# Row maxima turned as float32 and parted on the way out of PSUM, normalised rows moved to GpSimd, and three moves between engines in an attention pipeline

## What was changed

Five things are done. The negative maxima stay plain float32: the reductions negate, one more reduction takes the minimum of the first two, and the column pair of four heads is turned as float32, where before VectorE made a float32r high part and a low part first and eight columns were turned. The parting happens behind the turn: ScalarE copies the turned rows to `mT[0]`, VectorE takes PSUM less `mT[0]` to `mT[1]`, and each goes to `QK` by a DMA of its own. The normalised rows `xn` are made by GpSimd behind its power, no longer by VectorE. ScalarE makes all four copies of turned heads; VectorE made the second of them. TensorE turns a pair's values in the first beat of the next step, not in the last beat of the step in which ScalarE reads them.

```diff
--- before.py
+++ after.py
@@ -272,9 +272,8 @@
         ks = sb("ks", [P, NT, 3, RKV], F32R)
         qsT = sb("qsT", [2 * RQ, NT, P], F32R)
         ksT = [sb(f"ksT_{n}", [3 * RKV, NT, P], F32R) for n in range(2)]
-        mx = sb("mx", [P, 4, 2 * HG], F32)
-        nhl = sb("nhl", [P, 2, NT, 2, HG], F32R)
-        mT = sb("mT", [2 * HG, 2, T], F32R)
+        mx = sb("mx", [P, 2, 4, HG], F32)
+        mT = [sb(f"mT_{n}", [HG, 2, T], F32R) for n in range(2)]
         heads_out = sb("heads_out", [P, T], F32)
         inv_sum = sb("inv_sum", [P, NT, HG * 2], F32)
         oT = sb("oT", [P, T], F32)
@@ -549,13 +547,16 @@
 
             load_raw(0)
 
-            def place_maxima(g):
+            def place_maxima(g, part):
 
                 k = UNIT_NO[g, ("n",)]
-                sp.wait_ge(s_bfree[bank_of(k)], freed(k))
-                at_least(sp, s_st, HG * (g - 7))
-                sp.dma_start(QK[KQ:KK, g // PER % 2, 0, heads_of(g), :].bitcast(F32), mT[:, g % 2, :].bitcast(F32))\
-                    .then_inc(s_mrow[g % 2], 16)
+                if part == 0:
+                    sp.wait_ge(s_mhi, g + 1)
+                    at_least(sp, s_st, HG * (g - 7))
+                else:
+                    sp.wait_ge(s_bfree[bank_of(k)], freed(k))
+                sp.dma_start(QK[KQ + part:KQ + part + 1, g // PER % 2, 0, heads_of(g), :].bitcast(F32),
+                             mT[part][:, g % 2, :].bitcast(F32)).then_inc(s_mrow[g % 2], 16)
 
             def store_parts(b):
 
@@ -598,7 +599,8 @@
             for t, s in beats():
                 g = begun(t, s, NEG_AT + 1)
                 if g is not None:
-                    place_maxima(g)
+                    place_maxima(g, 0)
+                    place_maxima(g, 1)
                 if s == 0 and batch_at(t, -5) is not None:
                     store_parts(batch_at(t, -5))
                 if s == 2 and weights_at(t, 4) is not None:
@@ -756,6 +758,13 @@
                 if s == 0 and b is not None:
                     pool.wait_ge(s_var, b + 1)
                     nc.gpsimd.tensor_tensor(rstd[:, :], rstd[:, :], mhalf[:, :], ALU.pow).then_inc(s_rstd, 1)
+                    pool.wait_ge(s_rstd, b + 1)
+                    if b * NT >= TILES - GT:
+                        pool.wait_ge(s_wlo, 2 * NE)
+                    for j in range(NT):
+                        i = b * NT + j
+                        nc.gpsimd.tensor_scalar(xn[:, i, :], xres[:, i, :], mv[:, j, 0:1], rstd[:, j:j + 1],
+                                                ALU.subtract, ALU.mult).then_inc(s_xn, 1)
                 b = batch_at(t, -3)
                 if s == 0 and b is not None:
                     pool.wait_ge(s_ms, b + 1)
@@ -844,8 +853,8 @@
 
                 k = UNIT_NO[g, ("n",)]
                 sc.wait_ge(s_bfill, k + 1)
-                at_least(sc, s_mrow[g % 2], 16 * (g // 2))
-                act_f(mT[:, g % 2, :], B_PS[bank_of(k)][0:2 * HG, 0:T], ACT.Copy).then_inc(s_bfree[bank_of(k)], 1)
+                at_least(sc, s_mrow[g % 2], 32 * (g // 2))
+                act_f(mT[0][:, g % 2, :], B_PS[bank_of(k)][0:HG, 0:T], ACT.Copy).then_inc(s_mhi, 1)
 
             def read_values(g):
 
@@ -898,7 +907,7 @@
                 if s == 0 and group(t - 1):
                     part_heads(t - 1)
                 lag, i = TURN_AT[s]
-                if group(t - lag) and i != 1:
+                if group(t - lag):
                     put_stack(t - lag, i)
                 if s == 2 and group(t) and t % 2:
                     read_values(t)
@@ -1036,16 +1045,6 @@
                 steps.need()
                 V.tensor_scalar(rstd[:, :], mv[:, :, 1], LN_EPS, None, ALU.add).then_inc(s_var, 1)
 
-            def normalised(b):
-
-                i = b * NT
-                dve.wait_ge(s_rstd, b + 1)
-                if i >= TILES - GT:
-                    dve.wait_ge(s_wlo, 2 * NE)
-                for j in range(NT):
-                    V.tensor_scalar(xn[:, i + j, :], xres[:, i + j, :], mv[:, j, 0:1], rstd[:, j:j + 1],
-                                    ALU.subtract, ALU.mult).then_inc(s_xn, 1)
-
             def small_products(b, steps):
 
                 low = banks[1][:, :].rearrange("p (j c) -> p j c", j=NT)
@@ -1091,35 +1090,30 @@
                 V.tensor_tensor(turned[:, :, :, hh:DR], rope_part[:, :, :, 0:hh], sin_t[:, :, :, hh:DR], ALU.mult)\
                     .then_inc(s_turned, 1)
 
-            def put_stack(g, i):
-
-                k = UNIT_NO[g, ("t", i)]
-                dve.wait_ge(s_bfill, k + 1)
-                V.tensor_copy(stacked(g, i), B_PS[bank_of(k)][0:KQ, :].rearrange("p (h t) -> p h t", h=HG))\
-                    .then_inc(s_bfree[bank_of(k)], 1)
-
             def head_max(g, n):
 
                 k = UNIT_NO[g, ("m", n)]
                 dve.wait_ge(s_bfill, k + 1)
-                V.tensor_reduce(mx[:, 0:3, g % 2 * HG + n], B_PS[bank_of(k)][:, 0:3 * P].rearrange("p (a c) -> p a c", a=3),
-                                AX.X, ALU.max).then_inc(s_bfree[bank_of(k)], 1)
+                V.tensor_reduce(mx[:, g % 2, 0:3, n], B_PS[bank_of(k)][:, 0:3 * P].rearrange("p (a c) -> p a c", a=3),
+                                AX.X, ALU.max, negate=True).then_inc(s_bfree[bank_of(k)], 1)
 
             def negative_max(g):
 
-                heads = slice(g % 2 * HG, (g % 2 + 1) * HG)
                 for n in range(HG):
                     k = UNIT_NO[g, ("m", n)]
                     if n == HG - 1 or bank_of(UNIT_NO[g, ("m", n)]) != bank_of(UNIT_NO[g, ("m", HG - 1)]):
                         dve.wait_ge(s_bfree[bank_of(k)], freed(k))
-                V.tensor_tensor(mx[:, 3, heads], mx[:, 0, heads], mx[:, 1, heads], ALU.max).then_inc(c_b, 1)
-                dve.wait_ge(c_b, g + 1)
                 if g >= 2:
                     dve.wait_ge(s_bfill, UNIT_NO[g - 2, ("n",)] + 1)
-                V.tensor_scalar(nhl[:, g % 2, :, 0, :], mx[:, 2:4, heads], -1.0, None, ALU.mult).then_inc(c_n, 1)
-                dve.wait_ge(c_n, g + 1)
-                V.scalar_tensor_tensor(out=nhl[:, g % 2, :, 1, :], in0=mx[:, 2:4, heads], scalar=-1.0,
-                                       in1=nhl[:, g % 2, :, 0, :], op0=ALU.mult, op1=ALU.subtract).then_inc(s_nm, 1)
+                V.tensor_reduce(mx[:, g % 2, 3, :], mx[:, g % 2, 0:2, :].rearrange("p a n -> p n a"), AX.X, ALU.min)\
+                    .then_inc(s_nm, 1)
+
+            def low_max(g):
+
+                k = UNIT_NO[g, ("n",)]
+                dve.wait_ge(s_mhi, g + 1)
+                V.tensor_tensor(mT[1][:, g % 2, :], B_PS[bank_of(k)][0:HG, 0:T], mT[0][:, g % 2, :], ALU.subtract)\
+                    .then_inc(s_bfree[bank_of(k)], 1)
 
             def norm_pair(pair):
 
@@ -1337,11 +1331,11 @@
                 g, n = staged(t, s, MAX_AT)
                 if g is not None:
                     head_max(g, n)
+                g = begun(t, s, NEG_AT + 1)
+                if g is not None:
+                    low_max(g)
                 if s == 1 and group(t):
                     rotate_turned(t)
-                lag, i = TURN_AT[s]
-                if group(t - lag) and i == 1:
-                    put_stack(t - lag, i)
                 if (t, s) == (-7, 3):
                     split_small()
                 if (t, s) == (-6, 1):
@@ -1353,8 +1347,6 @@
                 if (t, s) == (-1, 3):
                     list_constants()
                     dve.wait_ge(s_rope, 16)
-                if s == 1 and batch_at(t, -6) is not None:
-                    normalised(batch_at(t, -6))
                 b = batch_at(t, -6)
                 if s == 3 and b is not None:
                     dve.wait_ge(s_xh, b + 1)
@@ -1531,8 +1523,7 @@
                 pe.wait_ge(s_nm, g + 1)
                 bank_free(k)
                 for j in range(NT):
-                    ins = nc.tensor.transpose(B_PS[bank_of(k)][0:2 * HG, j * P:(j + 1) * P].bitcast(F32R),
-                                              nhl[:, g % 2, j, :, :].rearrange("p a h -> p (a h)"), identr[:, :])
+                    ins = nc.tensor.transpose(B_PS[bank_of(k)][0:HG, j * P:(j + 1) * P], mx[:, g % 2, 2 + j, :], ident[:, :])
                 ins.then_inc(s_bfill, 1)
 
             def head_scores(g, n):
@@ -1540,7 +1531,7 @@
                 ps, m, par, h = ST_PS[n % 2], HG * g + n, g // PER % 2, head_of(g, n)
                 q, k = QK[0:KK, par, 0, h, :], QK[0:KK, par, 1, h, :]
                 if n == 0:
-                    pe.wait_ge(s_mrow[g % 2], 16 * (g // 2 + 1))
+                    pe.wait_ge(s_mrow[g % 2], 32 * (g // 2 + 1))
                 at_least(pe, s_exp, m - 1)
                 mm(ps[:, P:3 * P], k[:, 0:P], q, start=True, stop=False, skip_group_check=True)
                 mm(ps[:, 0:P], k[:, P:T], q[:, P:T], start=False, stop=False, skip_group_check=True)
@@ -1690,6 +1681,8 @@
                     turn_parted(t - lag, i)
                 if values_at(t, s) is not None:
                     group_values(values_at(t, s))
```

(7 more changed lines are left out.)

## What the kernel has to compute

```python
x = L0_attn_x                                     # 16 x 256 x 128
xn = (x - mean(x)) / sqrt(var(x) + 1e-5)
out = x + attention(xn) + mixture_of_experts(xn)

# attention, 16 heads of 8 content and 32 rotated elements
kv_c = rms_norm(xn @ W_kv) * g_kv                 # rank 32
q_c = xn @ W_q                                    # rank 64
q = concat(heads(q_c @ W_qdec), rope(heads(q_c @ W_qrope)))
k = concat(heads(kv_c @ W_kdec), rope(heads(xn @ W_krope)))
v = heads(kv_c @ W_vdec)
attn = softmax(causal(q @ k.T / sqrt(40)))        # 256 x 256 for each head
return (attn @ v) @ W_o

# mixture: top 2 of 8 experts, 128 -> 512 -> 128, silu, and a shared expert times 0.1
```

## The kernel as it stood

| what | measured |
|---|---|
| median of three runs | 898.79 us |
| the profiled execution's own time | 890.72 us |
| its span | 889.0 us |
| TensorE matmul busy | 698.5 us (79%) |
| VectorE busy | 662.7 us (75%) |
| ScalarE busy | 515.9 us (58%) |
| GpSimd busy | 383.5 us (43%) |
| chain that ended last, by engine | PE 50%, DVE 35%, issue 9%, ACT 3%, POOL 2% |
| chain, VectorE line 1119 / 1121 / 1046 | 6% / 3% / 3% of the span |
| VectorE's reduction of a head's scores, line 1105 | 554 ns, 256 times |
| ScalarE's copy of turned heads, line 840 | 599 ns, 192 times |
| ScalarE's doubled copy of high parts, line 865 | 1271 ns, 64 times |
| GpSimd's add of 128x512, line 733 | 1281 ns, 64 times |

### Its profile

The page is one execution under the profiler, slowest core; times in us unless marked ns, Lnnn a source line. Parts: engine busy times, 40 slices in busy tenths (PEclk is TensorE's granted clock), DMA queues, the critical chain, the costliest instruction groups (busy, mean ns, idle before and its releaser), DMA issues.

```text
span 889.0 us, 16429 instructions
## 1 busy us (share of the span) xinstructions
PE 698.5 (79%) x5478; PEld 608.5 (68%) x5478; DVE 662.7 (75%) x1546; ACT 515.9 (58%) x1006; POOL 383.5 (43%) x346
## 2 busy tenths in 40 slices
PE   1577678787687877787787887877766899999996
PEld 0577577776676767676676776766655688888885
DVE  4687878777887877777787767777763876768896
ACT  1355555655655565656565656646634667777763
POOL 3564435455654555444444444435420000056674
PEclk9988978979988888899889999979978999999998
DMA  7022020202021120100011100000037468788853
GB/s 197 25 72 84 3 84 11 88 22 79 20 79 63 34 94 11 64 23 8 29 35 46 47 8 23 9 8 14 20 111 228 154 189 247 243 269 284 277 176 95
DMA packets 51553, 79.36 MB, mean 89 GB/s; under 512 B 5889, under 2 KB 31470, under 8 KB 51470
## 3 DMA queue, kind: packets, MB, share of 16 engines
q1 hardware_dynamic: 46798, 69.23, 24.1%
q0 software_dynamic: 4096, 8.40, 3.2%
q10 hardware_dynamic: 576, 0.69, 0.3%
HBM read 47.82 MB, written 29.88 MB: 87 GB/s over the span
## 4 chain that ended last, share of the span: by engine, by line
PE 50%; DVE 35%; issue 9%; ACT 3%; POOL 2%; ACTq 1%; DMA 1%; DVEq 0%; POOLq 0%
DVE nhl L1119 6%; DVE mx L1105 5%; PE bank L1732 5%; PE projections L1668 4%; PE bank L1668 4%; PE bank L1507 4%; DVE rot L1083 3%; DVE t L1091 3%; DVE nhl L1121 3%; DVE xn L1046 3%; PE bank L1545 3%; PE bank L1736 2%; PE bank L1522 2%; PE bank L1548 2%; PE bank L1525 2%
## 5 line engine op out<-in xcount | busy, mean ns | idle before, releaser
L1105 DVE TENSOR_REDUCE mx<-bank 128x3 f32<-128x384 f32 x256 | 141.8, 554 | 105.2 <-PE bank L1525 104.5
L834 ACT ACTIVATE prob<-bank 128x384 f32<-128x384 f32 x256 | 125.9, 492 | 137.2 <-PE bank L1548 135.7
L738 POOL TENSOR_TENSOR heads_parted<-rot,heads_parted 128x640 fp32r<-128x640 f32 x64 | 99.6, 1556 | 138.1 <-ACT heads_parted L865 137.5
L1507 PE MATMUL bank<-identr,heads_parted 128*120 128x128 f32 x1024 | 149.1, 276 | 4.9 <-DVE mx L1105 3.3
L840 ACT ACTIVATE QK<-bank 120x512 fp32r<-120x512 f32 x192 | 114.9, 599 | 38.6 <-PE bank L1507 33.5
L796 POOL DMA_INDIRECT QK<-expert_outs,out_at x64 | 66.9, 1046 | 147.1 <-DMA expert_outs<-prob 129.1
L1507 PEld LDWEIGHTS bank<-identr,heads_parted 128*120 128x120 f32 x1024 | 119.4, 151 | 9.3 <-DVE mx L1105 6.8
L1409 DVE TENSOR_TENSOR QK<-vaug,QK 128x512 fp32r<-128x512 f32 x124 | 86.2, 698 | 36.7 <-ACT QK L954 34.4
L1522 PE MATMUL bank<-QK 120*128 120x256 f32 x256 | 104.8, 409 | 4.4 <-DVE mx L1105 4.3
L733 POOL TENSOR_TENSOR rot<-rot,t 128x512 f32<-128x512 f32 x64 | 82.0, 1281 | 58.0 <-DVE t L1091 57.8
L1534 PE MATMUL bank<-identr,nhl 128*8 128x128 f32 x128 | 18.7, 229 | 105.0 <-DVE nhl L1121 105.0
(11 more groups left out here) (227 smaller groups left out, 1828.7 us busy)
## 6 DMA issues: line engine op xcount, KB each, us to landing
wb<-weight_parts SPq DMA_DIRECT2D x46, 512.0 KB, 4.8
weight_parts<-wb SPq DMA_DIRECT2D x18, 512.0 KB, 3.9
rot<-expert_rows SPq DMA_DIRECT2D x23, 256.0 KB, 4.3
expert_outs<-prob SPq DMA_DIRECT2D x23, 256.0 KB, 4.8
xn<-in_L_ffn_W SPq DMA_DIRECT2D x16, 256.0 KB, 4.6
xn_parts<-wb SPq DMA_DIRECT2D x16, 256.0 KB, 2.5
heads_parted<-xn_parts SPq DMA_DIRECT2D x8, 512.0 KB, 4.5
expert_rows<-zeros SPq DMA_DIRECT2D x15, 256.0 KB, 2.6
```

The source lines that it names most:

```text
L738: nc.gpsimd.tensor_tensor(low_of(g), rotated(g), high_of(g)[:, :, 0:D], ALU.subtract).then_inc(s_lo, 1)
L834: act_f(prob[:, g % 2 * HG + n, :], ST_PS[n % 2][:, 0:3 * P], ACT.Exp, scale=SCALE).then_inc(s_exp, 1)
L1105: V.tensor_reduce(mx[:, 0:3, g % 2 * HG + n], B_PS[bank_of(k)][:, 0:3 * P].rearrange("p (a c) -> p a c", a=3), AX.X, ALU.max).then_inc(s_b ...
L1507: ins = nc.tensor.transpose(B_PS[bank_of(k)][0:KQ, n * P:(n + 1) * P].bitcast(F32R), parted(g)[:, j * PH + 2 * n + odd, :], identr[:, :])
```

## Forecast, written ahead of the run

The prediction took a loop between VectorE and TensorE to bound the 9.6 us attention step, no engine being full. Of 1.7 us it counted 0.75 us over 64 steps, 48 us of 899, giving 851 us, range 824 to 880.

## Timing with the edit

Run time went down by 9.5%.

The kernel after takes 809.23 us (median of 10 runs, 805.72 to 814.1) against 894.39 us before (10 runs, 888.99 to 902.98): a ratio of 0.9053, 95% interval 0.9018 to 0.9088. That is 85 us less. All ratios come from the executions in the faster of the chip's two states alone, so they differ slightly from the quotients of the medians beside them. The forecast was 851 us, with a range of 824 to 880: the direction was right and the size much too small.

The account below looks back on a forecast made before the run.

Parts of the forecast that it names:

- The loop: Attention part: VectorE's maxima, parting, turn and next scores set the 9.6 us step; shortening the maxima could save 1.2 us.
- the 893 ns of the small operation: VectorE's parting of the maxima, eight elements: mostly waiting, beginning and ending with GpSimd's 1.27 us add.
- the pair's turn: TensorE's turn of a pair's values in attention: moving it could save up to 0.5 us a step.
- VectorE's own work: Attention: VectorE's work drops by roughly 1.8 us a step, losing parting, copy and xn rows, gaining a 0.4 us subtraction.
- TensorE's own work: Attention: TensorE's work is 7.4 us of a 9.6 us step, so little more than 2 us can be gained.
- the discount: Attention: of 1.7 us a step on the loop, only 0.5 to 1.1 us was counted, 0.75 likely.
- ScalarE's extra copy: Attention: the new 0.6 us copy stands behind ScalarE's 1.27 us copy and frees a ring bank later than VectorE did.
- The way to the other side: Attention: two banks each stall TensorE about 1 us a step, GpSimd's xn delays low parts; 910 us; slower 0.07.
- a bank held until VectorE's subtraction: Attention: this held bank stalls TensorE by about 1 us a step, within the case ending at 910 us.

## Review

### Why the direction was right and the size was not

**The main cause.** The gain of 85 us comes for the most part from the end of a hold: in the kernel before, three VectorE operations on four or eight elements a partition stood between the maxima and their turn, and 61 of these 192 operations were held until a GpSimd operation had ended. Together they took 92.2 us in 64 groups. With the same three operations in the same place, only written as reductions with one input (the turn made in float32, the low part zero), the kernel took 834.2 us against 900.7, a ratio of 0.925 (0.920 to 0.930), and the three took 31 us. With the old maxima path alone put back in the kernel after, it took 881.4 us, a ratio of 0.979, and the gain was nearly gone.

**What the trace shows of the hold, beside the skill.** The operation on eight elements took 171 ns at the least and 1266 ns at the median, and the longest, 1283 ns, is as long as GpSimd's add of 128x512, 1281 ns on average. The reductions never took more than 173 ns, and 122 of the 192 ran wholly inside a GpSimd operation. The Trainium skill, page SBUF — State Buffer, section "Who interferes with whom", states that `tensor_scalar` can take a mode which contends with GpSimd and that the second of the two to issue then fully blocks, that an operation with two SBUF inputs contends with GpSimd's reads, and that `tensor_reduce` on trn2 never contends. The traces agree with all three: 1266 ns for the `tensor_scalar`, up to 1108 ns for the two-input operation behind it, at most 173 ns for the reductions. Which mode the `tensor_scalar` took no trace shows.

**The loop, rightly named.** The prediction said that the step is set by a loop of VectorE's maxima, their parting, their turn and the next scores, and that the 893 ns of the small operation were mostly waiting for GpSimd. Both are borne out. It sized this at 1.2 us a group; the three operations fell from 92.2 to 9.8 us, which is 1.29 us a group. It also allowed up to 0.5 us a group for the pair's turn; that wait fell from 29.7 to 1.0 us. It had VectorE's own work fall by roughly 1.8 us a step; it fell by (662.7 - 567.3) / 64 = 1.49 us, as four kinds of operations that the change does not touch (those on `ks`, `smt` and `pr`) grew from 20.7 to 45.1 us in all.

**The step that failed: TensorE's own work taken as fixed, and the discount built on it.** The prediction had 1.7 us a group on the loop, took TensorE's own 7.4 us in a step of 9.6 as a floor, and wrote "I count 0.5 to 1.1 us a step, 0.75 likely", for 48 us. Measured is 675.4 - 591.3 = 84 us over 64 groups, or 1.31 us a group, to the start of the last Exp; the last stage did not move.

- The term that was put at nothing, without a reason, is TensorE's busy time. From 60 us to the last Exp it fell from 469.3 to 437.4 us, 0.50 us a group. The granted clock in that part rose from 0.87 to 0.93, as a mean between the chip's two levels of 1.2 and 2.4 GHz, while TensorE's busy share rose from 76% to 82%. From 300 to 500 us, where the clock rose from 0.89 to 0.97, one matmul's busy time fell from 106 to 97 ns. Nothing was changed in the matmuls of the scores. With the reductions alone, which take no matmul away, the busy time was already down to 444.6 us and the clock up to 0.92.
- TensorE's idle time in the same part fell from 146.1 to 93.9 us, 0.81 us a group. That is near the 0.75 that the prediction counted, but not for its reasons. The floor left 2.2 us, more than the 1.7 in question, so it could not bound the gain.
- ScalarE's extra copy behind its 1.27 us one was to give back part. With that copy put back on VectorE the kernel took 824.0 us, a ratio of 0.921 (0.911 to 0.930) against 0.905 (0.902 to 0.909) with it on ScalarE: its place on ScalarE is a gain of about 14 us.

**The way to the other side, half true.** The prediction named a bank held until VectorE's subtraction as a stall for TensorE. It is there, 41.0 us in 43 waits at one line and 10.6 us in 14 at another, together 0.81 us a group, and is now the largest wait of TensorE. It does not turn the result: the wait that it follows fell by 103.3 - 22.9 = 80.4 us. The new maxima path alone gave less (ratio 0.938, 0.932 to 0.945) than the reductions alone (0.925, 0.920 to 0.930), though it has two operations less in front of the turn. This bank is not shown to be why: TensorE was idle for 111.8 us with the one and 111.6 us with the other, and the two executions differ in its busy time, 449.9 against 444.6 us.

**The smaller parts.** With the pair's turn put back in its old beat the kernel took 824.4 us, a ratio of 0.916 (0.911 to 0.921): worth about 9 us, where 27 us of waiting went away, since the bank of the subtraction took up part of it. With xn made by VectorE again the ratio was 0.914 (0.902 to 0.926), which can't be told from 0.905. Counted one at a time from the kernel after, the maxima path is worth (0.9789 - 0.9053) x 894 = 66 us of the 85. The three others without it gave only 2.1%; there the three small operations took 127.4 us and not 92.2, with 71 of them held and not 61, so what freed VectorE elsewhere was in part lost again in the holds.

### What to carry to other kernels

When an operation on a handful of elements has a median many times its minimum, and its end falls on the end of a GpSimd operation, the duration is a wait written as work: look at minimum, median and maximum, not at the mean, and change the form of the operation before removing anything. One input in SBUF was not enough here, since the `tensor_scalar` had one; what was never held was a reduction, and the subtraction that reads one of its two inputs from PSUM (401 to 412 ns). If such an operation stands in the loop that sets the step, count the hold in full, and do not discount it by an engine that still has slack, nor take TensorE's busy time as fixed while its granted clock is below full: with 61 us less in the small operations and no operation removed, the kernel was 66 us shorter. And a step made behind a read, as the subtraction here, keeps its buffer: put it in the sum as the wait of whoever needs that buffer next.

### What the runs showed of the hardware that was not expected

A reduction over an axis of one element, used as a plain copy with a sign, took 161 ns at the median where the `tensor_scalar` for the same eight elements took 1266 ns at the median, and 171 ns at the least. The granted clock in the attention part followed the waits: 0.89 before, 0.95 with the reductions alone, 0.97 after (300 to 500 us), so that ending a wait also shortened TensorE's own work. GpSimd makes a 128x128 tile of xn in 793 ns, and VectorE took 911 ns for it on average before, with a minimum of 334.
